# Four graph layers on eight cores: three of the first loads move from SyncE to ScalarE, and matrices 1 and 2 move up in SyncE's queue

## The chip, the cores and the metric

The kernel runs on the 8 NeuronCores of one Trainium2 chip, all with the same program on different graphs. The metric is the device time in microseconds (us) of the slowest core. Four of the cores lie on each of two dies.

## The reference

128 graphs of 64 nodes with 384 features go through four layers, each closed by a residual sum and a layer norm:

```python
x = _layernorm(x + _L0_gnn_ref(x, adj, ...))   # DIGCN: two inner layers, h @ wl.T, h @ ws.T, h @ wr.T
x = _layernorm(x + _L1_gnn_ref(x, adj, adj, ...))  # attention of 12 heads with an additive bias
x = _layernorm(x + _L2_gnn_ref(x, adj, ...))   # attention of 12 heads masked by adj
x = _layernorm(x + _L3_gnn_ref(x, adj, ...))   # relational: two inner layers
```

What matters here is the first inner layer of DIGCN, where the kernel starts:

```python
u = jnp.einsum('bid,bjd->bij', h, h) / temper
a = jax.nn.softmax(u, axis=-1)
delta = a * adjacency_matrix
attn = delta / (jnp.sum(delta, axis=-1, keepdims=True) + 1e-10)
hl = h @ wl.T + b_l          # matrix 0
hr = h @ wr.T + b_r          # matrix 1
hs = h @ ws.T + b_s          # matrix 2
ctx = (attn * upper) @ hl + diag(attn) * hs + (attn * lower) @ hr
```

## The kernel before

Each core has 16 graphs, worked on in pairs: an item `n` is two graphs (128 rows of 384 features) in one of the inner layers, 8 pairs (`PAIRS`) for each layer. Three stages (DIGCN, attention, relational) run over their items as software pipelines with fixed lags. The order on each engine is written out by hand in the blocks `sync`, `tensor`, `scalar`, `vector` and `gpsimd`; semaphores join them. No scheduler reorders anything, so an engine that waits holds up all that stands behind the wait.

Products are made in two parts: an operand is split into `hi` (rounded to fp32r, made by ScalarE) and `lo` (the rest, made by VectorE), and each 384-deep product is 3 chunks (`C`) of 3 matmuls (`three`, L529). The matrices are split in the same way from the buffer `w_raw`: ScalarE writes `w_hi` (L919), VectorE `w_lo` (L1168), chunk by chunk.

The start, in order of dependence, for pair 0: input 0 (`x_loaded[0]`) lands; TensorE transposes it (`transpose_x`, L563); ScalarE takes `xt_hi` (`take_hi`, L885) and the plain copy (L890); TensorE makes the product with itself (L628); ScalarE takes the three chunks of matrix 0 as they land (`take_first_weights`, L919, waiting for `first_in[0..2]`); VectorE makes `xt_lo` and the three `w_lo`; TensorE multiplies chunk by chunk (L529). Only behind that does TensorE transpose input 1 (`x_loaded[1]`, L563), then the masked scores of pair 0 (L589). VectorE's masks wait for the edges (`edges_loaded`, L1183). Matrices 1 and 2 are taken by ScalarE later, in the step of pair 1, by the same `take_first_weights`. SyncE, having issued its first loads, waits for matrix 1 (`weights_in[1]`) before it issues input 2, the vectors and the rest. Other matrices follow when `w_raw` comes free.

Before the first transposes TensorE runs some matmuls on a tile of zeros (L642), whose results nobody reads.

Of the kernel before, what the change touches and what calls it, by code (L numbers as in the profile page):

```python
# [6 lines left out]
def four_graph_layers(nc, x, adj, adj_t, weights, vectors, qk_bias, beta, out):  # L7
# [50 lines left out]
    x_t = x.rearrange("(t g) n d -> t (g n) d", g=2)  # L58
    out_t = out.rearrange("(t g) n d -> t (g n) d", g=2)
    adj_c = adj.rearrange("(t g) n m -> t (g n) m", g=2)  # L60
# [3 lines left out]
    with ctx:  # L64
        def sb(name, shape, dt=fp32):
            return ctx.enter_context(nc.sbuf_tensor(name, shape, dt))

        def semaphore(name):
            return ctx.enter_context(nc.semaphore(name))
# [20 lines left out]
        normed = sb("normed", [P, PAIRS, D])  # L90
# [4 lines left out]
        edges = sb("edges", [P, 2, N])  # L95
# [114 lines left out]
        x_loaded = [semaphore(f"x_loaded{t}") for t in range(PAIRS)]  # L210
        edges_t_loaded = Loads("edges_t_loaded", REL)
        edges_loaded = Loads("edges_loaded", ALL)
# [113 lines left out]
        def turned(n):  # L326

            return bank[:, EARLY_T_BANK if RUN <= n < RUN + EARLY else T_BANK, 0:D]
# [5 lines left out]
        def whole(n):  # L334

            if n // PAIRS in DIGCN:
                return plain[:, n % 2].rearrange("p (c i) -> p c i", c=C)
            return whole_inputs[:, n % 4]
# [23 lines left out]
        def stage_of(n):  # L362
            return n // RUN
# [53 lines left out]
        def _(sp):  # L417
            def load_x(t):
                sp.dma_start(normed[:, t], x_t[t]).then_inc(x_loaded[t], 16)

            def load_matrix(m):
                if m >= RAW:
                    sp.wait_ge(weights_lo, C * (m - RAW + 1))
                p, k = matrix_of(m)
                sp.dma_start(w_raw[:, m % RAW], weights[MATS[p][0] + k]).then_inc(weights_in[m % RAW], 16)
# [20 lines left out]
            def load_edges(n):  # L446

                t, b = n % PAIRS, n % 2
                for used in (addend_ready, delta_ready, umask_ready):
                    if used.has(n - 2):  # L450
                        sp.wait_ge(*used.upto(n - 2))
                sp.dma_start(edges[:, b], adj_c[t]).then_inc(edges_loaded.sems[b], 16)
                if n // PAIRS in REL:
                    sp.dma_start(edges_t[:, b], adj_t[t]).then_inc(edges_t_loaded.sems[b], 16)
# [13 lines left out]
            load_x(0)  # L468
            for c in range(C):
                sp.dma_start(w_raw[:, 0, c], weights[0][:, c]).then_inc(first_in[c], 16)  # L470
            load_x(1)
            load_edges(0)
            load_matrix(1)
            load_edges(1)
            load_matrix(2)
            sp.wait_ge(weights_in[1], 16)
            load_x(2)
# [398 lines left out]

        @block.scalar
        def _(act):
            def take_hi(n):

                act.wait_ge(*xt_ready.upto(n))
                if n >= 4:
                    used = (value_ready[2], v_ready, u_ready)[stage_of(n - 4)]
                    act.wait_ge(*used.upto(n - 4))
                nc.scalar.activation(xt_hi[:, n % 4].rearrange("p c i -> p (c i)"), turned(n), ACT.Copy  # L885
                                     ).then_inc(xt_hi_ready.sem, 1)
                if n // PAIRS in GRAPH:
                    if n // PAIRS in DIGCN and u_ready.has(n - 2):
                        act.wait_ge(*u_ready.upto(n - 2))
                    nc.scalar.activation(whole(n), turned(n).rearrange("p (c i) -> p c i", c=C), ACT.Copy  # L890
                                         ).then_inc(xt_plain_ready.sem, 1)
# [53 lines left out]
            def digcn_steps():  # L945
# [12 lines left out]
                def begin(s):  # L958

                    if s == 0:  # L960
                        take_hi(0)
                        take_first_weights((0,))
                        exponentials(0)
                    elif s == 1:
                        take_hi(1)
                        copy_value(0, 0)
                        exponentials(1)
                        take_first_weights((1,))
                        copy_value(1, 0)
                        take_first_weights((2,))  # L970
                        take_hi(2)
                        copy_value(0, 1)
                        exponentials(2)
                        copy_value(1, 1)
                    elif s == 2:
                        take_hi(3)
                        for m in range(2):
                            copy_value(2, m)
# [921 lines left out]
```

## Time and profile before

| | |
|---|---|
| median of 3 runs | 373.43 us (373.29 to 373.51) |
| profiled execution | 373.06 us, of which the span from first to last instruction is 371.3 us on the slowest core (core 0) |
| spans of the eight cores | 369.7 to 371.3 us |
| TensorE busy | 354.3 us, 95% of the span |
| VectorE, ScalarE, GpSimd busy | 72%, 57%, 56% |
| DMA over the span | 65 GB/s; 164 GB/s over the first 45 us |

A device time lies a little over the span because it also holds what comes before the first and after the last instruction (here 1.76 us). The engines' names in the rows are PE (TensorE matmul), PEld (its weight load), DVE (VectorE), ACT (ScalarE), POOL (GpSimd) and SPq (SyncE's queue of DMA issues). Times are us from the span's start.

### The profile page before, as it was taken

To read this page: it belongs to the slowest core of one execution; us is meant where nothing else is said; L and a number is where in the kernel's file an instruction comes from. 1 tells how busy PE (TensorE), PEld (TensorE's weight loads), DVE (VectorE), ACT (ScalarE), POOL (GpSimd) and SP (SyncE) were. 2 spreads that over 40 slices of the span, in tenths; PEclk is the share of its full clock that TensorE was granted. 3 is DMA by queue.
4 is the path that set the end of the run, shared out by engine and by line. 5 is a ranking of instruction groups with operands and counts; after the bars stand their busy time and mean duration, and the time that the engine had idled before them with its cause. 6 is when DMAs were issued, how large, how long until landed. Compare 5 with 4: busy or idle time off the path is not lost.

```text
span 371.3 us, 9348 instructions; the slowest of 8 cores (369.7 to 371.3 us)
## 1 busy us (share of the span) xinstructions
PE 354.3 (95%) x3206; PEld 318.7 (86%) x3206; DVE 269.0 (72%) x742; ACT 210.3 (57%) x462; POOL 206.8 (56%) x394
## 2 busy tenths in 40 slices
PE   6899999999999999999999999999999999999970
PEld 3887798898988999999999999999899898998950
DVE  2549789998997977888876795665465664566785
ACT  4655767666665374655566757655655536345340
POOL 7045636447677362444455666677573553656763
PEclk9899999999999999999999999999999999999995
DMA  7890423301202113113121311433221000010111
GB/s 179 199 291 9 116 69 91 113 7 49 68 9 68 28 31 102 29 48 90 27 77 27 91 29 37 107 93 94 70 66 24 10 9 14 9 36 31 34 51 60
DMA packets 21120, 24.05 MB, mean 65 GB/s; under 512 B 11344, under 2 KB 18000, under 8 KB 21072
## 3 DMA queue, kind: packets, MB, share of 16 engines
q1 hardware_dynamic: 21072, 23.44, 24.1%
q8 instruction: 26, 0.43, 0.5%
q14 instruction: 22, 0.18, 0.2%
HBM read 18.62 MB, written 1.57 MB: 54 GB/s over the span
## 4 chain that ended last, share of the span: by engine, by line
PE 86%; DVE 4%; POOL 3%; issue 3%; DMA 2%; ACT 1%; SPq 0%; POOLq 0%; DVEq 0%; ACTq 0%
PE bank L529 61%; PE bank L563 4%; PE bank L760 4%; PE bank L743 4%; PE bank L612 3%; PE bank L715 3%; PE bank L831 3%; PE bank L616 3%; DMA w_raw<-in_weights 2%; PE bank L628 1%; PE bank L589 1%; PE bank L776 1%; DVE stats L1216 1%; POOL attn_work L1707 1%; DMA edges<-in_adj 0%
## 5 line engine op out<-in xcount | busy, mean ns | idle before, releaser
L529 PE MATMUL bank<-w_hi,xt_hi 128*128 128x384 f32 x240 | 87.2, 363 | 1.8 <-DVE w_lo L1168 1.7
L529 PE MATMUL bank<-xt_hi,w_hi 128*128 128x256 f32 x288 | 83.1, 289 | 0.1
L529 PE MATMUL bank<-w_hi,xt_lo 128*128 128x384 f32 x240 | 81.1, 338 | 0.0
L529 PE MATMUL bank<-w_lo,xt_hi 128*128 128x384 f32 x240 | 81.1, 338 | 0.0
L529 PE MATMUL bank<-xt_lo,w_hi 128*128 128x256 f32 x288 | 79.9, 277 | 0.0
L529 PE MATMUL bank<-xt_hi,w_lo 128*128 128x256 f32 x288 | 79.8, 277 | 0.0
L529 PEld LDWEIGHTS bank<-xt_hi,w_hi 128*128 128x128 f32 x288 | 54.1, 188 | 3.1 <-issue 2.7
L1707 POOL TENSOR_TENSOR attn_work<-attn_work,vec 128x384 f32<-128x384 f32 x32 | 33.0, 1053 | 42.7 <-ACT attn_work L953 42.7
L529 PEld LDWEIGHTS bank<-xt_lo,w_hi 128*128 128x128 f32 x288 | 54.2, 188 | 0.0
L529 PEld LDWEIGHTS bank<-xt_hi,w_lo 128*128 128x128 f32 x288 | 54.1, 188 | 0.0
L529 PEld LDWEIGHTS bank<-w_hi,xt_hi 128*128 128x128 f32 x240 | 45.7, 190 | 5.0 <-issue 1.7
L1153 DVE TENSOR_TENSOR xt_lo<-bank,xt_hi 128x384 fp32r<-128x384 f32 x48 | 26.5, 552 | 31.1 <-ACT whole_inputs L890 19.7
L529 PEld LDWEIGHTS bank<-w_lo,xt_hi 128*128 128x128 f32 x240 | 45.8, 191 | 0.0
L529 PEld LDWEIGHTS bank<-w_hi,xt_lo 128*128 128x128 f32 x240 | 45.5, 189 | 0.0
L953 ACT ACTIVATE attn_work<-bank 64x384 f32<-64x384 f32 x64 | 31.0, 485 | 11.3 <-PE bank L529 8.9
L1760 POOL TENSOR_TENSOR attn_work<-attn_work,top 128x384 f32<-128x384 f32 x32 | 26.6, 831 | 19.4 <-DVE top L1440 17.3
L885 ACT ACTIVATE xt_hi<-bank 128x384 fp32r<-128x384 f32 x48 | 23.5, 492 | 22.1 <-PE bank L563 20.2
L1794 POOL TENSOR_TENSOR graph_work<-graph_work,vec 128x384 f32<-128x384 f32 x15 | 15.3, 1023 | 30.8 <-ACT graph_work L999 30.6
L1662 POOL TENSOR_SCALAR zln<-zmv 128x1 f32<-128x1 f32 x32 | 7.6, 238 | 42.9 <-DVE zmv L1271 41.8
L1017 ACT ACTIVATE attn_work<-attn_work 128x384 f32<-128x384 f32 x32 | 16.8, 526 | 22.4 <-POOL attn_work L1760 22.4
L925 ACT ACTIVATE normed<-z,zln 128x384 f32<-128x384 f32 x31 | 22.0, 711 | 10.8 <-POOL zln L1668 10.6
L1161 DVE TENSOR_TENSOR w_lo<-w_raw,w_hi 128x384 fp32r<-128x384 f32 x48 | 26.6, 576 | 0.0
(140 smaller groups left out, 765.2 us busy)
## 6 DMA issues: line engine op xcount, KB each, us to landing
w_raw<-in_weights SPq DMA_DIRECT2D x18, 576.0 KB, 4.4
v_in<-v_kept_tile SPq DMA_DIRECT2D x64, 49.5 KB, 2.0
vec<-in_vectors SPq DMA_DIRECT2D x6, 288.0 KB, 4.6
normed<-in_x SPq DMA_DIRECT2D x8, 192.0 KB, 6.1
edges<-in_adj SPq DMA_DIRECT2D x48, 32.0 KB, 1.8
out<-normed SPq DMA_DIRECT2D x8, 192.0 KB, 1.9
vec<-in_vectors SPq DMA_DIRECT2D x2, 480.0 KB, 6.8
vec<-in_vectors SPq DMA_DIRECT2D x4, 192.0 KB, 5.0
```

The lines of the kernel that those rows point to most:

```text
L529: last = nc.tensor.matmul(outp, l(c), r(c), start=(c == 0 and k == 0), stop=(c == C - 1 and k == 2))
L563: last = nc.tensor.transpose(turned(n)[:, c * P:(c + 1) * P], source(n)[:, c * P:(c + 1) * P], ident[:, :])
L743: last = nc.tensor.matmul(bank[halves[g], a, c * P:(c + 1) * P], q_in[rows, buf, c, j, halves[g]], k_in[rows, buf, c, 2 * j + g].rearrange ...
L885: nc.scalar.activation(xt_hi[:, n % 4].rearrange("p c i -> p (c i)"), turned(n), ACT.Copy).then_inc(xt_hi_ready.sem, 1)
L925: nc.scalar.activation(target(n), z_of(n), ACT.Identity, bias=zln[:, n % 2, 2:3], scale=zln[:, n % 2, 1:2]).then_inc(fin_ready.sem, 1)
L953: last = nc.scalar.activation(values[to, n % 2, g * D:(g + 1) * D], bank[halves[g], side_bank(n, m), 0:D], ACT.Copy)
L1017: nc.scalar.activation(probs[:, 2 * first:2 * end], shifted[:, 2 * first:2 * end], ACT.Exp, scale=SCALE[n // PAIRS]).then_inc(probs_ready[ ...
L1153: nc.vector.tensor_tensor(xt_lo[:, n % 4].rearrange("p c i -> p (c i)"), turned(n), xt_hi[:, n % 4].rearrange("p c i -> p (c i)").bitcast( ...
L1161: nc.vector.tensor_tensor(w_lo[:, w, c], w_raw[:, m % RAW, c], w_hi[:, w, c].bitcast(fp32), ALU.subtract).then_inc(weights_lo, 1)
L1707: nc.gpsimd.tensor_tensor(both, both, vec[:, n // PAIRS % 2, g], ALU.add).then_inc(sides_kept[g].sem, 1)
L1760: nc.gpsimd.tensor_tensor(shifted[:, slots], scores[:, slots], top[:, n % 2, slots].unsqueeze(2).broadcast_to([P, count, N]), ALU.subtract ...
L1794: nc.gpsimd.tensor_tensor(lin_values[:, n % 2], lin_values[:, n % 2], vec[:, n // PAIRS % 2, 0], ALU.add).then_inc(lin_kept.sem, 1)
```

## The change

SyncE no longer issues input 1 and the first two blocks of edges; it issues matrices 1 and 2 directly behind the three chunks of matrix 0. ScalarE issues input 1 and the two blocks of edges at the head of its program, behind a wait for input 0.

```diff
@@ sync
             load_x(0)
             for c in range(C):
                 sp.dma_start(w_raw[:, 0, c], weights[0][:, c]).then_inc(first_in[c], 16)
-            load_x(1)
-            load_edges(0)
             load_matrix(1)
-            load_edges(1)
             load_matrix(2)
             sp.wait_ge(weights_in[1], 16)
             load_x(2)
@@ scalar
         def _(act):
+            act.wait_ge(x_loaded[0], 16)
+            act.dma_start(normed[:, 1], x_t[1]).then_inc(x_loaded[1], 16)
+            for b in range(2):
+                act.dma_start(edges[:, b], adj_c[b]).then_inc(edges_loaded.sems[b], 16)
+
             def take_hi(n):
```

SyncE at the head of the program, before (`normed<-in_x` is an input, `w_raw<-in_weights` a chunk of 384 or a whole matrix of 1152 columns, `edges<-in_adj` a block of edges, `vec<-in_vectors` the vectors):

```order
L419 DMA normed<-in_x 128x384
L470 DMA w_raw<-in_weights 128x384 x3
L419 DMA normed<-in_x 128x384
L452 DMA edges<-in_adj 128x64
L425 DMA w_raw<-in_weights 128x1152
L452 DMA edges<-in_adj 128x64
L425 DMA w_raw<-in_weights 128x1152
L419 DMA normed<-in_x 128x384
L479 DMA vec<-in_vectors 64x1152 x2
```

and the same place in the changed kernel:

```order
L419 DMA normed<-in_x 128x384
L470 DMA w_raw<-in_weights 128x384 x3
L425 DMA w_raw<-in_weights 128x1152 x2
L419 DMA normed<-in_x 128x384
L476 DMA vec<-in_vectors 64x1152 x2
```

The second `normed` row of before (input 1) and both `edges` rows are gone, and the two matrices stand directly behind the three chunks; the `normed` row that is left behind them is input 2.

ScalarE at the head of its program, before (`xt_hi<-bank` is the first `take_hi`, `graph_work<-bank` its plain copy, `w_hi<-w_raw` the chunks of matrix 0):

```order
L877 UNCONDITIONAL_BRANCH
L885 ACT_TABLE_LOAD
L885 ACTIVATE xt_hi<-bank 128x384
L890 ACTIVATE graph_work<-bank 128x384
L919 ACTIVATE w_hi<-w_raw 128x384 x3
L939 ACTIVATE graph_work,expsum<-graph_work,low 128x64
```

and in the changed kernel:

```order
L874 UNCONDITIONAL_BRANCH
L877 DMA normed<-in_x 128x384
L879 DMA edges<-in_adj 128x64 x2
L887 ACT_TABLE_LOAD
L887 ACTIVATE xt_hi<-bank 128x384
L892 ACTIVATE graph_work<-bank 128x384
L921 ACTIVATE w_hi<-w_raw 128x384 x3
L941 ACTIVATE graph_work,expsum<-graph_work,low 128x64
```

The three issues stand ahead of the load of ScalarE's function table, which was the first thing that engine did; the first of them carries the wait for input 0.

## Rows read from the trace of the kernel before

**Rows 1.** Spans of cores 0, 2 and 3: us, mean granted clock.
```profile
core 0: 371.3 us, clock 0.984
...
core 2: 370.8 us, clock 0.989
core 3: 371.2 us, clock 0.990
```

**Rows 2.** Chain that ended last, core 0, first 13 us: start, us, what.
```profile
2.18 5.99 DMA w_raw<-in_weights
...
9.36 0.79 PE bank L529 x3
```

**Rows 3.** Transposes of inputs on PE: cores 0, 3, 1 and 2 in turn.
```profile
9.99 0.49 PE L563 MATMUL bank<-ident,normed 128*128 128x128 f32 x3
18.31 0.49 PE L563 MATMUL bank<-ident,normed 128*128 128x128 f32 x3
...
9.95 0.49 PE L563 MATMUL bank<-ident,normed 128*128 128x128 f32 x3
17.36 0.49 PE L563 MATMUL bank<-ident,normed 128*128 128x128 f32 x3
339.04 0.49 PE L563 MATMUL bank<-ident,hidden_or_k 128*128 128x128 f32 x3
...
9.31 0.49 PE L563 MATMUL bank<-ident,normed 128*128 128x128 f32 x3
338.12 0.49 PE L563 MATMUL bank<-ident,hidden_or_k 128*128 128x128 f32 x3
...
9.64 0.49 PE L563 MATMUL bank<-ident,normed 128*128 128x128 f32 x3
```

**Rows 4.** Timeline of ScalarE, core 0: start, us, instruction, [idle before <- releaser].
```profile
0.79 1.28 ACT L885 ACT_TABLE_LOAD   x1 [0.79 <-PEq L1892]
4.83 0.49 ACT L885 ACTIVATE xt_hi<-bank 128x384 fp32r<-128x384 f32 x1 [2.76 <-PE bank L563]
...
8.19 0.52 ACT L919 ACTIVATE w_hi<-w_raw 128x384 fp32r<-128x384 f32 x1 [1.40 <-DMA w_raw<-in_weights]
...
13.02 1.33 ACT L919 ACTIVATE w_hi<-w_raw 128x384 fp32r<-128x384 f32 x3
16.28 1.35 ACT L919 ACTIVATE w_hi<-w_raw 128x384 fp32r<-128x384 f32 x3
```

**Rows 5.** Timeline of SyncE's issues, core 0.
```profile
2.66 0.43 SPq L419 DMA_DIRECT2D normed<-in_x  x1
3.13 0.43 SPq L452 DMA_DIRECT2D edges<-in_adj  x1
...
10.79 0.33 SPq L419 DMA_DIRECT2D normed<-in_x  x1
```

**Rows 6.** Input 0's DMA on cores 0, 2, 3: KB, us from issue to landing.
```profile
normed<-in_x SPq DMA_DIRECT2D x1, 192.0 KB, 2.7
...
normed<-in_x SPq DMA_DIRECT2D x1, 192.0 KB, 3.2
...
normed<-in_x SPq DMA_DIRECT2D x1, 192.0 KB, 3.1
```

**Rows 7.** Timeline of PE, core 0: last zero matmuls, first and sixth matmul with matrix 0.
```profile
4.63 0.81 PE L642 MATMUL bank<-y 128*128 128x384 f32 x2
...
6.91 0.42 PE L529 MATMUL bank<-w_hi,xt_hi 128*128 128x384 f32 x1 [0.58 <-DVE w_lo L1168]
...
7.90 0.34 PE L529 MATMUL bank<-w_hi,xt_lo 128*128 128x384 f32 x1
```

**Rows 8.** Stretches of core 0: busy us by engine, PEclk, DMA share, GB/s.
```profile
8.00:11.30 3.30, 1.46 (x9) 0.96 (x7) 1.43 (x8) 1.63 (x6) 1.53 (x8) 1.00 0.84 277
11.40:14.70 3.30, 3.25 (x20) 3.14 (x21) 2.31 (x11) 2.52 (x7) 0.00 (x0) 0.50 0.83 146
```

**Rows 9.** Input 1's DMA, core 0: KB, us from issue to landing.
```profile
normed<-in_x SPq DMA_DIRECT2D x1, 192.0 KB, 6.2
```

## The prediction

> **What bounds the kernel now.** I read the spans of the cores first, then TensorE's transposes on several cores side by side, then the chain that ended last, and last the timelines of ScalarE and SyncE around it. Behind the start TensorE is the bound, and a shift at the start stays to the end: core 3 transposes input 1 at 9.95 us and core 1 at 9.31 (0.64 apart), and at the last pairs of the relational stage they stand at 339.04 and 338.12, 0.92 apart [rows 3]. So the question is when TensorE transposes input 1 (the **mark**), what its clock does around it, and what the slowest core makes of both.
>
> On core 0 the chain up to the mark is the third chunk of matrix 0. It is issued at 2.18, lands 5.99 us later at 8.17 and its matmuls start at 9.36 [rows 2], which puts the mark at 9.99 [rows 3]. From landing to mark is 1.82 us. ScalarE had time before it: it idled 2.76 us ahead of `xt_hi` at 4.83 and 1.40 ahead of the third chunk at 8.19 [rows 4]. Its function table was loaded from 0.79 to 2.07, while it had nothing to do [rows 4]. That load is 1.28 us and free.
>
> **Matrices 1 and 2 earlier: nothing gained.** SyncE would issue matrix 1 one input and one block of edges earlier, at 2.66 in place of 3.61 (two issues of 0.43 with their gaps, 0.47 each [rows 5]). But no one waits for it. SyncE's next issue, which waits for matrix 1, comes at 10.79 [rows 5], so matrix 1 has landed by then, and ScalarE takes it at 13.02, and matrix 2 at 16.28, with no DMA wait shown [rows 4]. A microsecond less there is worth 0 from 13.02 on. Input 2 behind SyncE's wait isn't transposed before 18.31 or 17.36 [rows 3], 6.5 us after its issue, so an earlier release is worth 0 too. Were matrix 1 later instead, its cover is 13.02 - 10.79 = 2.2 us.
>
> **ScalarE's three issues and the table load behind them: the cost.** Input 0 is issued at about 0.79 and lands 2.7 us later on core 0, 3.1 on core 3, 3.2 on core 2 [rows 6]: at 3.49, 3.89 and 3.99. Only then does ScalarE begin to issue. No row shows an issue by ScalarE. The nearest are SyncE's, one every 0.47 us [rows 5]; the lower end is nothing, the upper twice that, and I take 0.47. Three are 1.41. Behind them stands the table load, 1.28 [rows 4], which nothing covers any more. With 0.1 for gaps, `xt_hi` starts at landing + 2.8: 6.3 on core 0, 6.7 on core 3, 6.8 on core 2, where core 0 had 4.83. If an issue were free it would be 4.9 to 5.4.
>
> From there nothing is waited for but ScalarE, VectorE and TensorE in turn. TensorE's first matmul with matrix 0 came 2.08 us behind `xt_hi` (6.91 - 4.83), and the sixth started 0.99 later at 7.90 [rows 4, 7]. Two more steps of 0.17 to 0.18 bring the third chunk to 3.25 behind `xt_hi`, and its three matmuls, 0.5 to 0.6 us, bring the mark to `xt_hi` + 3.8. That is 10.1 on core 0, 10.5 on core 3 and 10.6 on core 2, if the third chunk still lands by 8.3. The mark moves by 0.1 on core 0 (its late third chunk hides the rest) and by 0.55 on core 3. Added to the spans of 371.3 and 371.2 (core 2: 370.8) [rows 1] this gives 371.4 and 371.75; core 2, whose mark stood at 9.64 [rows 3], loses 0.96 and ends at 371.8. So without the clock the slowest span is 371.8, or +0.5.
>
> **The clock.** On core 0 TensorE was busy 1.46 of the 3.30 us from 8.0 to 11.3, and then the granted clock was 0.50, the lower of its two levels (1.2 GHz), from 11.4 to 14.7 [rows 8]. This fall cost it 8.32 - 7.41 = 0.91 us between the first two marks against core 3 [rows 3]. In the changed kernel TensorE has only the product of pair 0 with itself between the last zero matmuls, at 5.44 us [rows 7], and the first matmul with matrix 0 at `xt_hi` + 2.08 = 8.4 to 8.9. That is three microseconds almost empty, longer than any such stretch of before, on all eight cores, and the wait of about 1 us behind the mark stays. I expect the lower clock on several cores and so on one of the slow ones. Its price is 0.9 by rows 3; the upper end is half of 3.3 us, 1.65, when all the work under it is on the path, the lower end is 0.
>
> **Sum.** 371.8 + 0.9 = 372.7 against a span of 371.3: +1.4. On the profiled execution of 373.06 that is 374.5, on the median of 373.43 (0.37 above it) 374.8. I take 374.6.
>
> **The loads that moved.** Input 1 is issued at 3.5 to 4.0 by ScalarE in place of 2.66. If it again takes 6.2 us [rows 9] it lands at 9.8 to 10.2, just ahead of the mark at 10.1 to 10.6. That cover is about 0.3 us; every microsecond beyond is one on the mark. The edges' masks aren't on TensorE's path until the product of input 1 with itself, about 1.4 us behind the mark, so they may land at 11.
>
> By the Trainium skill (DMA: Bandwidth & Descriptors, Queues, rings and completion order) each DMA engine takes packets in turn from the queues that have work, and loads issued from a second engine run on the same 16 DMA engines. By that rule input 1 and the edges would go between the packets of matrix 0 and matrix 1 and no longer wait behind them; before, all were one queue, so the trace doesn't show it. It speaks against any gain in bandwidth from the second issuer, and it makes a rival, the third below.
>
> **The rivals.**
> 1. *Covered* (chance 0.30). No fall of the clock on a slow core, or one where it has cover. The loss is then +0.1 to +0.5, time 373.5 to 373.9, inside the 0.2% (0.75 us) that a measurement of this kernel tells from no change. For it: only core 0 of eight shows a fall at the start, though core 3 idled nearly as much. Against it: the empty stretch gets about three times as long.
> 2. *ScalarE free later still* (0.05). The trace doesn't show that an ACTIVATE can start straight behind a table load, since the one of before was followed by 2.76 us of idle time [rows 4]. If ScalarE stays closed as long again as the load, 1.3 us, the mark moves by 1.3 more on each core: 375.9.
> The Trainium skill (ScalarE: Activation LUTs, What ACT_TABLE_LOAD costs) has a drain of about 1.38 us behind a load of 1.28. The row agrees on the 1.28; by the page's sum the time would be an estimated 376.0.
> 3. *The third chunk or input 1 late* (0.11). With input 1 taking turns with it, the third chunk may land later by up to what input 1 itself took behind it: 2.66 + 6.2 = 8.86 against 8.17 [rows 2, 5, 9], 0.7. The mark is then 8.86 + 1.82 = 10.7, only 0.1 to 0.2 over the sum; but on a core where input 1 lands a microsecond later than 6.2 us after its issue the mark moves by 0.7: 375.3. The point from which it decides is a landing of input 1 at 10.6.
> 4. *Faster* (0.04). SyncE's queue holds 224 KB less between chunk and matrix. If issues by ScalarE cost next to nothing (`xt_hi` by 5.4) and the third chunk, with less behind it, lands by 7.5 everywhere, all cores have the mark of core 1, 9.31; core 3 gains 0.64, and core 0 that and perhaps its clock: time 372.5. It decides only if both hold, since with the table load ahead of it `xt_hi` at 5.5 or later gives a mark no earlier than core 1's.
>
> **How the numbers follow.** The forecast has 0.50, from 373.8 to 375.4. Rival 1 is no change, 2 and 3 slower, 4 faster; of the forecast's chance a tenth or so is a fall that costs under 0.3 us and so within 0.2%. Slower: 0.45 + 0.16 = 0.61. Same: 0.30 + 0.05 = 0.35. Faster: 0.04. The range from 373.3 to 375.8 leaves out rivals 2 and 4 and a part of 3, near 0.15 in all.
>
> **What the profile would show.** On ScalarE three DMA issues from 3.5 to 4.0 on, then the table load, which ends near 6.2 to 6.7, then `xt_hi` at once; the wait of `xt_hi` for TensorE gone. The third chunk of `w_hi` with little or no DMA wait. The mark at 10.0 to 10.6 on all cores, closer together than 9.31 to 9.99 of before. A clock of 0.50 somewhere between 8 and 14 us on more than one core. Matrix 1 taken at 13 to 14 without a DMA wait. I am wrong if `xt_hi` starts before 5.5 us (issues are cheap), if the clock stays whole on the slow cores, or if TensorE waits for input 1 or for the scores of pair 0.

## The result, and the profile after

The changed kernel takes 377.37 us (median of 4, 377.00 to 377.94) against 373.39 (373.29 to 373.51): ratio 1.0113, 95% interval 1.0091 to 1.0134. It is 4.0 us slower. Forecast were 374.6, with a range from 373.3 to 375.8: the sign was right, the size wrong by more than a factor of three.

The profiled execution took 377.0 us, with these spans, which answer to [rows 1] (core, us, mean granted clock):

```profile
core 0: 373.4 us, clock 0.987
...
core 3: 373.8 us, clock 0.976
...
core 5: 375.3 us, clock 0.984
```

The slowest core is now core 5. The chain that ended last on it, over its first microseconds (start, us, what), answers to [rows 2]:

```profile
3.68 0.39 ACTq L877
...
4.10 1.50 ACTq L879
...
5.62 1.53 ACTq L879
...
7.19 1.28 ACT L887
...
8.48 0.49 ACT xt_hi L887
...
10.55 3.22 PE bank L526 x9
13.77 0.65 PE bank L560 x3
```

ScalarE's issues stand on the chain, and the two small blocks of edges (L879) hold the engine for 1.50 and 1.53 us, where SyncE needed 0.43 [rows 5]. The table load of 1.28 us stands behind them. `xt_hi` starts at 8.48, where the forecast had 6.3 to 6.8. Then the nine matmuls with matrix 0 take 3.22 us: they start 0.32 us apart, where before they started 0.17 to 0.18 apart. The chain goes through ScalarE's issues and not through the landing of input 1.

Three views of the changed kernel say the rest: ScalarE's two issues of edges together (cores 5, 0 and 4), the stretch of low clock on core 5, and TensorE's transposes of input 1 (cores 5, 0, 3 and again 3 for input 2, to be read against [rows 3]):

```profile
4.10 3.06 ACTq L879 DMA_DIRECT2D edges<-in_adj  x2
...
4.11 2.02 ACTq L879 DMA_DIRECT2D edges<-in_adj  x2
...
4.13 1.36 ACTq L879 DMA_DIRECT2D edges<-in_adj  x2
...
8.50:15.00 6.50, 4.98 (x25) 4.32 (x25) 3.16 (x13) 3.08 (x9) 1.03 (x8) 0.50 0.88 232
```

```profile
13.57 0.84 PE L560 MATMUL bank<-ident,normed 128*128 128x128 f32 x3
...
12.49 0.49 PE L560 MATMUL bank<-ident,normed 128*128 128x128 f32 x3
...
11.55 0.90 PE L560 MATMUL bank<-ident,normed 128*128 128x128 f32 x3
20.93 0.49 PE L560 MATMUL bank<-ident,normed 128*128 128x128 f32 x3
```

The mark stands at 11.55 to 13.57 us on the eight cores, where it was 9.31 to 9.99. The two DMAs that matter on core 0 (KB, us from issue to landing) answer to [rows 9]:

```profile
w_raw<-in_weights SPq DMA_DIRECT2D x1, 576.0 KB, 6.9
...
normed<-in_x ACTq DMA_DIRECT2D x1, 192.0 KB, 8.3
```

Matrix 1, issued at 2.64, lands at 9.5. Input 1, issued at 3.70 by ScalarE, lands at 12.0, 2.5 us behind matrix 1. Before, it landed at 8.9. On the eight cores it landed at 11.5 to 12.5.

So two paths reach the mark at almost the same time. One is input 1's landing. The other is ScalarE's late `xt_hi` and the matmuls behind it. On cores 0, 1, 2, 5 and 6 input 1 had landed 0.2 to 1.1 us before the mark, and TensorE went from the nine matmuls straight into the transposes: the last of them came from the second path, and the low clock stretched it. On core 5, the slowest, `xt_hi` at 8.48 + 3.8 gives 12.28 at full clock and input 1 landed at 12.5; the low clock put the mark at 13.57. On cores 3, 4 and 7 input 1 landed as the ninth matmul ended (11.5, 11.9 and 11.8 against marks of 11.55, 11.96 and 11.89). On these three the load of TensorE's weights for the transposes waited 0.3 to 0.4 us for it; the matmuls of no core show an idle wait for input 1.

### The profile page after: what moved, and what is told of

Its sections match the earlier page's. It is cut to its first block, busy times and chain, and to the rows that moved or that the text cites. A ratio compares the mean times of both kernels' runs of the same rounds, so it can differ in the third digit from the quotient of the medians.

```text
span 375.3 us, 9348 instructions; the slowest of 8 cores (372.7 to 375.3 us)
## 1 busy us (share of the span) xinstructions
PE 355.2 (95%) x3206; PEld 319.4 (85%) x3206; DVE 269.0 (72%) x742; ACT 210.3 (56%) x462; POOL 207.1 (55%) x394
## 4 chain that ended last, share of the span: by engine, by line
PE 85%; DVE 4%; POOL 3%; issue 3%; ACT 1%; DMA 1%; ACTq 1%; POOLq 0%; DVEq 0%
PE bank L526 60%; PE bank L560 4%; PE bank L757 4%; PE bank L740 3%; PE bank L609 3%; PE bank L712 3%; PE bank L828 3%; PE bank L613 2%; PE bank L625 1%; PE bank L586 1%; ACTq L879 1%; DMA normed<-in_x 1%; PE bank L773 1%; DVE stats L1218 1%; POOL attn_work L1709 1%
## 5 line engine op out<-in xcount | busy, mean ns | idle before, releaser
L927 ACT ACTIVATE normed<-z,zln 128x384 f32<-128x384 f32 x31 | 22.1, 712 | 11.8 <-POOL zln L1670 11.7
```

The source lines that it names most:

```text
L927: nc.scalar.activation(target(n), z_of(n), ACT.Identity, bias=zln[:, n % 2, 2:3], scale=zln[:, n % 2, 1:2]).then_inc(fin_ready.sem, 1)
```

## The experiments

Each is timed against the kernel before; the ratio is to before, with its 95% interval. "Theory A" and "Theory B" are those of the expectation just above.

**SyncE's order alone.** ScalarE issues nothing; the matrices stand ahead of input 1.

```diff
-            load_x(1)
-            load_edges(0)
             load_matrix(1)
-            load_edges(1)
             load_matrix(2)
+            load_x(1)
+            load_edges(0)
+            load_edges(1)
             sp.wait_ge(weights_in[1], 16)
```

Expected: 

> The order of the change alone: SyncE issues input 0, the three chunks, matrices 1 and 2, and only then input 1 and the edges; ScalarE issues nothing. Theory A (the place in the order costs: input 1 is served behind the 1152 KB of the two matrices, whoever issues it): input 1 lands at 11 to 12 us instead of 8.1 to 8.9, the mark (TensorE's transpose of input 1) stands at 11.1 to 12 on all cores, and the time is 375 to 376.5. Theory B (only ScalarE's lateness costs, its issues and the table load): input 1 lands by 10, the mark stays below 10.2 and the time is 373.2 to 373.9.

Measured: 377.84 us against 373.88, ratio 1.0096 (1.0059 to 1.0134). Core 0, SyncE's issues, then ScalarE's third chunk and TensorE's transposes of inputs 1 and 2:

```profile
3.59 0.43 SPq L419 DMA_DIRECT2D normed<-in_x  x1
...
4.06 1.49 SPq L452 DMA_DIRECT2D edges<-in_adj  x2
4.10 0.85 PE L563 MATMUL bank<-ident,normed 128*128 128x128 f32 x3
4.98 0.49 ACT L885 ACTIVATE xt_hi<-bank 128x384 fp32r<-128x384 f32 x1 [2.91 <-PE bank L563]
...
8.49 0.52 ACT L919 ACTIVATE w_hi<-w_raw 128x384 fp32r<-128x384 f32 x1 [1.81 <-DMA w_raw<-in_weights]
...
12.84 0.55 PE L563 MATMUL bank<-ident,normed 128*128 128x128 f32 x3 [2.39 <-DMA normed<-in_x]
...
22.55 0.49 PE L563 MATMUL bank<-ident,normed 128*128 128x128 f32 x3
```

`xt_hi` is on time at 4.98 and TensorE still waits 2.39 us for input 1, which took 9.2 us and landed at 12.8. The marks are 11.81 to 13.28. Theory B falls: the order alone costs about as much as the whole change, without one issue by ScalarE. Theory A has the mechanism, but its numbers were too low (landing by 12, time to 376.5). Part of what it left out is the clock: around and behind the mark, before which TensorE had stood idle, all eight cores show 0.50 for 3.5 us or more, and the transposes of input 2 came 8.6 to 10.0 us behind the mark (22.55 on core 0), where before they came 7.4 behind it on the seven cores without a fall. The row of the edges says one thing more: SyncE's own issues of them now took 1.49 us for two on core 0, and up to 2.97 on the other cores. So slow issues aren't peculiar to ScalarE.

**The table loaded first.** The changed kernel with a tiny ACTIVATE ahead of the wait.

```diff
         def _(act):
+            act.wait_ge(idle_rows_set, 1)
+            nc.scalar.activation(scratch[:, :], y[:, 0, 0:1], ACT.Copy)
             act.wait_ge(x_loaded[0], 16)
```

Expected: 

> The changed kernel with one tiny ACTIVATE ahead of ScalarE's wait, so that the function table is loaded at 0.8 us. Theory A (input 1's landing near 12.0 sets the mark): xt_hi starts 1.3 us earlier on every core, the mark stays at 11.5 to 12.3, and the time falls by less than 1 us, to 376.4 to 377.2, most of it by what the clock does. Theory B (ScalarE's lateness sets the mark): the mark and the time fall by 1.3 us or more, to 376.0 or below.

Measured: 377.85 us, 1.0091 (1.0061 to 1.0121): nothing gained beyond the measurement. The table load is gone from the path (core 6, ScalarE and TensorE):

```profile
5.85 0.49 ACT L890 ACTIVATE xt_hi<-bank 128x384 fp32r<-128x384 f32 x1 [3.56 <-PE bank L561]
...
13.00 0.55 PE L561 MATMUL bank<-ident,normed 128*128 128x128 f32 x3 [1.36 <-DMA normed<-in_x]
```

`xt_hi` starts at 5.85 instead of the 7.51 of the changed kernel's core 6, and the mark stands at 13.00, waiting for input 1. Over the eight cores `xt_hi` came at 5.7 to 7.0 instead of 6.4 to 8.5; the marks are 11.93 to 13.07, and now TensorE idles for input 1 on seven of them. Theory B falls; as Theory A has it the mark stayed late, but the time didn't fall. Making ScalarE less late gains nothing, because input 1 is as late. This doesn't say that ScalarE's lateness costs nothing by itself.

**The matrices held.** The changed kernel, but SyncE waits for chunk 0.

```diff
+            sp.wait_ge(first_in[0], 16)
             load_matrix(1)
             load_matrix(2)
```

Expected: 

> The changed kernel, but SyncE waits for chunk 0 of matrix 0 (lands at about 4.5) before it issues matrices 1 and 2, so ScalarE's issue of input 1 at 3.5 to 3.9 comes before them. Theory A: input 1 lands by 9.5 us, ahead of the matrices, the mark is set by ScalarE and by the clock alone, 10.0 to 11.0, and the time falls to 374.5 to 376. Theory B: the mark hardly moves, 377. A second question is why ScalarE's issues of the edges took 0.7 to 1.5 us each: if a backlog of 1152 KB of matrices already issued slows an issue, they take 0.43 to 0.5 here; if it is ScalarE or the small blocks themselves, they stay at 0.7 or more.

Measured: 375.93 us, 1.0051 (1.0031 to 1.0072), half of the loss. Core 1, the queues, ScalarE and TensorE:

```profile
3.41 0.39 ACTq L878 DMA_DIRECT2D normed<-in_x  x1
3.83 0.93 ACTq L880 DMA_DIRECT2D edges<-in_adj  x2
3.90 0.80 SPq L425 DMA_DIRECT2D w_raw<-in_weights  x2
...
6.08 0.49 ACT L888 ACTIVATE xt_hi<-bank 128x384 fp32r<-128x384 f32 x1
...
9.82 0.49 PE L561 MATMUL bank<-ident,normed 128*128 128x128 f32 x3
```

Two answers. The two issues of edges took 0.93 or 0.94 us together on all eight cores, 0.47 each, the price that the prediction had taken: on ScalarE or on SyncE they are slow where 1152 KB of matrices have just been issued. And where input 1 lands in time the mark is `xt_hi` + 3.8, as forecast: 6.08 + 3.8 = 9.88 against 9.82. On cores 1, 2, 3 and 7 input 1 took 4.5 to 5.9 us, their marks are 9.82 to 10.21 and their spans 370.4 to 371.3, no longer than cores of before. On the other four the mark is 11.00 to 11.60, for two reasons. On core 5 input 1, issued 0.7 us ahead of the matrices, took 7.7 us and TensorE waited for it. On cores 0, 4 and 6 input 1 had landed by 8.2 to 10.1; there the clock fell to 0.50 before the nine matmuls with matrix 0 or among them. On core 4, the slowest (374.2 us), it stayed there from 9.9 to 16.7, and the transposes of inputs 1 and 2 stand 8.88 us apart in place of 7.4:

```profile
11.00 0.84 PE L561 MATMUL bank<-ident,normed 128*128 128x128 f32 x3
...
19.88 0.49 PE L561 MATMUL bank<-ident,normed 128*128 128x128 f32 x3
```

So in this profile what is left of the loss lies mostly with the clock, and on one core with input 1.

**The matrices held and the table first.** Both edits together.

Expected: 

> The matrices held until chunk 0 of matrix 0 has landed, and the function table loaded first by a tiny ACTIVATE. Theory A (with input 1 ahead of the matrices ScalarE's path is what remains, and there the table load counts in full): xt_hi starts 1.3 us earlier than with the matrices held alone, at 4.9 to 5.4, and the time falls by 0.5 to 1.3 us against it, to within 1 us of before. Theory C (what remains is the later issue of input 1 behind input 0's landing): no change against the matrices held alone, ratio 1.004 to 1.006 to before.

Measured: 376.47 us, 1.0084 (1.0056 to 1.0111). Theory A falls, and the 1.004 to 1.006 of Theory C is only just touched by the interval. Between this and the run with the matrices held alone the intervals overlap, so "worse" isn't shown, but no gain came of an `xt_hi` at 5.0 to 5.4. On five cores TensorE waited for what landed late. On core 7 that was first input 1:

```profile
3.97 0.38 ACTq L881 DMA_DIRECT2D normed<-in_x  x1
...
4.16 0.80 SPq L426 DMA_DIRECT2D w_raw<-in_weights  x2
...
10.98 0.55 PE L562 MATMUL bank<-ident,normed 128*128 128x128 f32 x3 [1.70 <-DMA normed<-in_x]
```

On cores 0 and 2, with the two longest spans (374.0 and 374.4 us), it was the edges more than input 1. Core 0 has one of the earliest marks of all, and then this:

```profile
8.97 0.49 PE L562 MATMUL bank<-ident,normed 128*128 128x128 f32 x3
...
11.81 0.23 DVE L1189 TENSOR_TENSOR graph_work<-graph_work,edges 128x64 f32<-128x64 f32 x1 [3.58 <-DMA edges<-in_adj]
...
12.23 0.33 PE L588 MATMUL bank<-ident,graph_work 128*128 128x128 f32 x1 [2.77 <-DVE dsum L1190]
...
19.51 0.49 PE L562 MATMUL bank<-ident,normed 128*128 128x128 f32 x3
```

VectorE waits 3.58 us for the block of edges, 32 KB that took 7.5 us from issue to landing. TensorE transposes the masked scores directly behind input 1, so it idles 2.77 us there, and then it has the clock of 0.50 from about 13 to 16. The transposes of input 2 stand 10.54 us behind the mark in place of 7.4.

On core 7 input 1, 0.2 us ahead of the matrices but in another queue, took 7.0 us. On core 4, 1.3 us ahead, it took 4.0. Being a little ahead doesn't protect it: with gaps of 0.2 to 0.8 us it took 4.0 to 7.7 us in these two kernels, with 1.1 or more 4.0 to 5.4, as far as the sixteen cores show.

**One matrix ahead.** All on SyncE.

```diff
             load_matrix(1)
+            load_x(1)
+            load_edges(0)
+            load_edges(1)
             load_matrix(2)
```

Expected: 

> All on SyncE, with only matrix 1 (576 KB) ahead of input 1 and the edges, and matrix 2 behind them. If the delay of input 1 is the bytes issued ahead of it: two matrices ahead moved its landing from about 8.5 to about 12.5 us and cost 0.96% in the run with SyncE's order alone; one matrix should put it at 10 to 11 and cost 0.3 to 0.6%. If the cost came of something else in the order (matrix 2 itself, or a slow issue), it is either all there or gone.

Measured: 375.35 us, 1.0054 (1.0030 to 1.0077). Input 1 took 7.8 us on core 0, issued at 3.11: it landed at 10.9. With none, one and two matrices ahead it landed on core 0 at 8.9, 10.9 and 12.8, and the cost was 0, 0.54 and 0.96%. On the eight cores it landed at 8.1 to 9.0, 10.1 to 11.1 and 11.8 to 13.3; 10 to 11 was expected for one matrix. Each 576 KB is 1.9 to 2.0 us on core 0. This is the dose that ties the loss to the bytes issued ahead; it includes what the clock does around a late mark, 0.50 for a while on seven of the eight cores here. The two issues of edges took 1.1 to 1.8 us behind one matrix, between the 0.9 with none issued and the 1.5 to 3.0 behind two.

**More zero matmuls.** The changed kernel, `idle_products(1)` made `idle_products(4)` behind the transposes of input 0.

Expected: 

> The changed kernel with four zero matmuls in place of one between the transposes of input 0 and the product of pair 0 with itself, which fill some 2 us of TensorE's idle stretch from 5.4 to 8 us and delay nothing. Theory A (the mark is held by input 1's landing, but the lower clock under the first pairs costs about 1 us more behind it): the clock stays whole on most cores up to the mark, the mark stays near 12.0, and the time falls by 0.5 to 1.5 us to 375.9 to 376.9. If the lower clock has cover behind the late input 1, the time stays within 0.4 of 377.4.

Measured: 376.86 us, 1.0065 (1.0046 to 1.0084). The stretch of 5.5 to 8.5 us of core 0, in the changed kernel and with the zeros (PE busy, ..., PEclk, DMA share, GB/s):

```profile
5.50:8.50 3.00, 0.59 (x6) 0.12 (x6) 0.14 (x1) 2.33 (x4) 2.65 (x6) 1.00 0.94 241
9.00:12.20 3.20, 2.67 (x8) 2.70 (x9) 1.46 (x5) 1.00 (x4) 0.59 (x6) 0.50 0.94 250
```

```profile
5.50:8.50 3.00, 3.00 (x12) 1.50 (x12) 0.61 (x2) 2.80 (x5) 2.63 (x6) 1.00 0.94 233
8.50:12.20 3.70, 2.50 (x21) 1.75 (x19) 1.58 (x5) 1.03 (x4) 1.06 (x8) 1.00 0.98 313
...
12.22 0.55 PE L560 MATMUL bank<-ident,normed 128*128 128x128 f32 x3 [1.05 <-DMA normed<-in_x]
```

After a stretch in which TensorE was busy 0.59 of 3.0 us the clock was 0.50; after one filled with zeros it stayed at 1.00. The low clock remained on two cores of eight (2 and 5), only from 14.5 us on. But the mark stayed at 12.05 to 13.08: with the matmuls done earlier TensorE waited 0.4 to 1.5 us for input 1 instead, on all eight cores. Behind the mark the transposes of input 2 came after 7.45 us on six cores, as at full clock, and after 8.58 on the two others; in the changed kernel after 7.4 to 9.4. How much time this is worth isn't settled. The intervals of this ratio and of the changed kernel's (1.0091 to 1.0134) don't overlap, but the times differ by only 0.5 us (376.86 and 377.37), as the kernel before was itself 0.5 us apart in the two comparisons. Against the changed kernel with the table loaded first (1.0061 to 1.0121, same measurement of before) the intervals overlap, and the slowest spans are 375.2 and 375.3.

**The other way round.** The kernel before, with both blocks of edges ahead of the matrices and these held until chunk 0 has landed.

```diff
             load_x(1)
             load_edges(0)
-            load_matrix(1)
             load_edges(1)
+            sp.wait_ge(first_in[0], 16)
+            load_matrix(1)
             load_matrix(2)
```

Expected: 

> The kernel before with the matrices moved the other way: input 1 and both blocks of edges ahead, and matrices 1 and 2 held until chunk 0 of matrix 0 has landed, at 4.5. Theory D (the third chunk's landing, 5.3 to 6.0 us behind its issue, is stretched by what is issued behind it): it lands 0.3 to 0.7 us earlier, the mark moves to 9.3 to 9.6 on all cores, and the time is 0.1 to 0.3% below before. Theory E (only what is ahead of it counts): no change, or up to 0.3% slower where matrix 1 comes too late for its use at 13.

Measured: 373.35 us against 373.26, 1.0003 (0.9980 to 1.0026). No gain, as Theory E has it. The third chunk was taken at 7.1 to 8.7 us, against 7.5 to 8.2 before, and the marks are 9.05 to 10.60, so holding the matrices doesn't make it surer.

**Input 0 by ScalarE.** The kernel before, with `act.dma_start` of input 0 as ScalarE's first instruction and SyncE beginning with matrix 0.

Expected: 

> The kernel before, with input 0 issued by ScalarE at once, ahead of its table load, so that SyncE begins with matrix 0 at 0.8 and every later load of it is issued 0.47 us earlier. If the chain runs through the third chunk's issue, the mark moves by 0.2 to 0.5 us and the time by 0.05 to 0.15%, which is at the edge of what can be measured; if bandwidth and not the issue sets the landing, nothing moves. xt_hi isn't delayed: the table load ends at 2.5 instead of 2.1.

Measured: 373.18 us, 1.0001 (0.9987 to 1.0014). The third chunk came earlier on most cores, but input 0, beside chunk 0, came later (`xt_hi` at 5.10 to 6.06 instead of 4.83 to 5.01, against the expectation). The marks are 8.84 to 9.80 on seven cores and 10.94 on core 0, where they were 9.31 to 9.99: earlier on some, later on the one that is slowest here, so that the time stays. None of these kernels is faster than the one before.

## Why the prediction was wrong

**What bounds the kernel** was right. From the slowest core of before to that of now the mark moved by 3.6 us (9.99 to 13.57) and the span by 4.0. Core by core the marks moved by 1.6 to 3.9 and the spans by 2.1 to 5.3, so the mark carries most of it and the clock behind it part of the rest.

**Two steps failed.** By the rows of core 5, either alone puts the mark of the slowest core at 12.3 to 12.5, where the sum had 10.6.

The first is "If it again takes 6.2 us [rows 9] it lands at 9.8 to 10.2, just ahead of the mark". The 6.2 us of rows 9 was for an input 1 issued ahead of both matrices. In the changed kernel 1152 KB stand ahead of it, and it took 7.9 to 8.8 us. It landed at 11.5 to 12.5, 0.9 to 1.9 us past the point that the third rival named (10.6). The prediction looked for what matrices 1 and 2 would gain by going first and found nothing, rightly, but didn't charge their bytes to the load that they overtake. Rows of before had held the price: 576 KB of matrix 1 landed 1.9 us behind input 1 (10.79 less 8.86). Twice that is 3.9 us, and the run with SyncE's order alone shows just that, 8.9 to 12.8, and 0.96% of time.

The second is the sum of **ScalarE's three issues**: 1.41 us taken, 1.8 to 3.5 measured (0.4 for input 1, 1.36 to 3.06 for the edges), so `xt_hi` came at 6.4 to 8.5 and not at 6.3 to 6.8. The upper end given, twice SyncE's price, was passed on core 5. On that core, which sets the time, this term and the clock came last: 8.48 + 3.8 = 12.3, where the sum had 10.6 at most, and 13.57 at the low clock. The cause as far as shown is again the matrices just issued: 0.47 each where they were held, 0.7 to 1.5 each on SyncE too behind two that weren't held. The kernel before held a sign of it on core 3, where the issue of matrix 2, the ninth load of the queue, took 1.36 us and not 0.43:

```profile
4.52 1.36 SPq L425 DMA_DIRECT2D w_raw<-in_weights  x1
```

**The edges** had less cover than the prediction gave them. It let them land at 11, "about 1.4 us behind the mark". But TensorE transposes the masked scores directly behind input 1, 0.33 us behind the mark on core 0 before (10.32 against 9.99), and they need the edges. In the changed kernel the first block landed at 11.7 to 12.8, and VectorE waited for it on every core, here core 3:

```profile
11.78 0.23 DVE L1185 TENSOR_TENSOR graph_work<-graph_work,edges 128x64 f32<-128x64 f32 x1 [2.33 <-DMA edges<-in_adj]
```

The mark was so late itself that this cost TensorE little. With the mark forecast, 10.0 to 10.6, it would have been the next thing to wait for, as in the run with the matrices held and the table first.

**The table load** was right in place and size, 1.28 us behind the issues, with `xt_hi` directly behind it (7.19 + 1.28 = 8.47, start at 8.48 on core 5): no second closed time, so rival 2 falls. The Trainium skill (ScalarE: Activation LUTs, What ACT_TABLE_LOAD costs) has about 1.38 us of drain beside the load; no such gap stands behind this first load, and the measurement decides. The load stands on the chain of core 5, but moving it away gained nothing while input 1 was as late.

**From `xt_hi` to the mark, + 3.8**, held within 0.1 us on cores 1, 2, 3 and 7 of the run with the matrices held, where neither the clock nor input 1 came in between.

**The clock** was right in kind and too low in price. Records of seven of the eight cores show a stretch at 0.50 between 7.9 and 18.2 us; on the eighth, core 4, the matmuls start 0.32 us apart as on the others, and its records miss it. The price taken was 0.9. On core 5 the fall cost 1.3 us before the mark (13.57 against 12.28) and 0.3 behind it. On core 3, at the low level for 10 us, the transposes of input 2 came 9.38 us behind the mark against 7.41 before, 2.0 more.

**The turns of the queues.** The Trainium skill (DMA: Bandwidth & Descriptors, Queues, rings and completion order) was drawn on for rival 3: input 1 in a second queue would go between the packets of the matrices. In the changed kernel it landed behind both matrices all the same: on core 0 matrix 2 landed at about 11.7 and input 1 at 12.0, little better than the 12.8 in the single queue. So no run here shows that the second queue lets a load past what is already queued. Taking turns would fit the other direction: in the two kernels with the matrices held, input 1 was under way in ScalarE's queue when SyncE issued the matrices, and it took longer where they followed closely. Of bandwidth, where the page speaks against a gain from a second issuer, these runs show no clear gain either: from 3 to 11.5 us the eight cores moved 227 to 261 GB/s each with two queues and 220 to 249 with one.

**What stays open.** ScalarE's part alone, with input 1 left in its place on SyncE, wasn't run. In the run with the matrices held, four cores with `xt_hi` at 6.1 to 6.5 have spans no longer than before, but three others, at 6.4 to 6.7, had the low clock; what an `xt_hi` at 8.5 would cost without a late input 1 isn't measured. So how the 4.0 us divide between input 1, ScalarE and the clock isn't known, only that the order alone is enough for all of it. Nor is it shown why an issue takes longer with matrices issued just before.

## What to carry to other kernels

When loads are reordered, charge the bytes of what moves up to everything that it overtakes, and look for the first reader of each overtaken load: here two matrices, with 2.2 us of slack at their use on core 0, went past an input with 0.7 to 1.4 and blocks of edges with no more. In these runs a second issuing engine didn't take a load out of that line. And at a start where several engines wait in turn, removing one late thing shows nothing while another is as late: run the parts alone, and look on the slowest core which of them came last.

## What the runs showed that was not expected

- Issuing a block of 32 KB took 0.43 us on an engine in the profile before, and 0.6 to 1.5 behind two matrices of 576 KB issued at once, on either engine. ScalarE did nothing else in that time: its table load starts as the last issue ends (7.19 on core 5).
- Input 1, 192 KB, took from 4.0 to 9.7 us from issue to landing in these kernels, by what was issued ahead of it; with the matrices issued up to 0.8 us later in another queue it took 4.0 to 7.7.
- Zero matmuls in an empty stretch of 3 us held the clock at its higher level (1.00) where it had gone to 0.50; in the changed kernel the low level had lasted up to 10 us in the first 20 us of a core.
